# Channel-quarter layout of tokens, h1 and y, stepwise preload of kernel rows, and the first h2 formed from SBUF

**Profiler page.** The page is one execution under the profiler, slowest core; times in us unless marked ns, Lnnn a source line. Parts: engine busy times, 40 slices in busy tenths (PEclk is TensorE's granted clock), DMA queues, the critical chain, the costliest instruction groups (busy, mean ns, idle before and its releaser), DMA issues. The chain is left out here.

```text
span 3231.5 us, 49743 instructions
## 1 busy us (share of the span) xinstructions
PE 3032.8 (94%) x16147; PEld 2547.7 (79%) x16147; DVE 2027.8 (63%) x4337; ACT 1065.6 (33%) x1932; POOL 1224.6 (38%) x1026
## 2 busy tenths in 40 slices
PE   7866389999999999999999999999979999999998
PEld 6766368888888888888888888888758888888887
DVE  6863156556556556556565565565477788778875
ACT  4655233332332332332332332333233323333332
POOL 3930032222222222222223223222246677667755
PEclk8988689999999999999999999999989999999999
DMA  4466911111211211211211211111213322332232
GB/s 131 140 174 190 277 35 29 48 36 28 56 28 28 56 28 28 56 28 28 56 28 28 56 28 34 49 28 43 65 45 84 80 50 59 85 82 54 52 58 32
DMA packets 217017, 203.41 MB, mean 63 GB/s; under 512 B 84523, under 2 KB 194365, under 8 KB 214877
## 3 DMA queue, kind: packets, MB, share of 16 engines
q1 hardware_dynamic: 191910, 177.71, 18.9%
q0 software_dynamic: 23248, 24.33, 5.9%
q10 hardware_dynamic: 1766, 0.20, 0.0%
HBM read 110.05 MB, written 92.14 MB: 63 GB/s over the span
## 5 line engine op out<-in xcount | busy, mean ns | idle before, releaser
L88 PE MATMUL ps_m<-a_hi,w_hi 128*128 128x504 f32 x2048 | 807.5, 394 | 13.0 <-DVE w_lo L858 13.0
L90 PE MATMUL ps_m<-a_hi,w_lo 128*128 128x504 f32 x2048 | 796.1, 389 | 0.0
L89 PE MATMUL ps_m<-a_lo,w_hi 128*128 128x504 f32 x2048 | 795.8, 389 | 0.0
L1009 ACT ACTIVATE relu<-ps_m,rb 128x504 f32<-128x504 f32 x512 | 349.2, 683 | 1221.9 <-PE ps_m L90 1221.9
L978 POOL CAST a_part<-a_rest 128x504 bf16<-128x504 f32 x256 | 206.3, 806 | 1378.0 <-DVE a_rest L1134 1378.0
L88 PEld LDWEIGHTS ps_m<-a_hi,w_hi 128*128 128x128 f32 x2048 | 385.4, 188 | 91.0 <-DVE w_lo L858 13.4
L90 PEld LDWEIGHTS ps_m<-a_hi,w_lo 128*128 128x128 f32 x2048 | 385.1, 188 | 80.2
L89 PEld LDWEIGHTS ps_m<-a_lo,w_hi 128*128 128x128 f32 x2048 | 385.7, 188 | 75.1
L1740 PE MATMUL ps_o<-d_w,d_a_hi 128*128 128x512 f32 x1216 | 429.0, 397 | 0.0
L1131 DVE CAST a_part<-relu 128x504 bf16<-128x504 f32 x256 | 108.3, 423 | 510.3 <-ACT relu L1009 508.7
L1637 ACT ACTIVATE d_relu<-ps_d,d_b 128x512 f32<-128x512 f32 (+1 forms) x320 | 208.5, 665 | 556.0 <-PE ps_d L90 531.1
(11 more groups left out here) (263 smaller groups left out, 4575.5 us busy)
## 6 DMA issues: line engine op xcount, KB each, us to landing
rows_scratch<-rows SPq DMA_DIRECT2D x32, 608.0 KB, 6.6
d_rows<-rows_scratch SPq DMA_DIRECT2D x7, 2432.0 KB, 8.6
w_raw<-in_L_ffn_eW SPq DMA_DIRECT2D x16, 1024.0 KB, 11.4
h_scratch<-xn SPq DMA_DIRECT2D x64, 252.0 KB
c_h<-h_scratch SPq DMA_DIRECT2D x32, 504.0 KB
c_y<-y_scratch SPq DMA_DIRECT2D x32, 504.0 KB
result<-c_h SPq DMA_DIRECT2D x32, 504.0 KB
x_in<-in_x SPq DMA_DIRECT2D x64, 224.0 KB
```

The source lines that it names most:

```text
L88: pe.matmul(out, w_hi, x_hi, start=start, stop=False)
L89: pe.matmul(out, w_hi, x_lo, start=False, stop=False)
L90: return pe.matmul(out, w_lo, x_hi, start=False, stop=stop)
L1009: act.activation(relu[:, t % RELU], ps_m[t % MM][:, 0:GT], ACT.Relu, bias=bias[:, t:t + 1]).then_inc(relu_done, 1)
```

**Timings so far.**

| | us |
|---|---|
| median of 3 runs (lowest, highest) | 3228.9 (3225.23, 3232.39) |
| the profiled execution, its time | 3233.57 |
| the profiled execution, its span | 3231.5 |
| TensorE busy with matmuls | 3032.8 (94%) |
| VectorE, ScalarE, GpSimd busy | 2027.8, 1065.6, 1224.6 |
| data moved by DMA | 203.41 MB, mean 63 GB/s |

**Computes.**

```python
# 1 tokens: a causal 32-tap average, then two projections (one output frame more: T = 126)
s = conv_general_dilated(pad(x), decay_w per channel); h1 = (s @ Wv.T + bv * sum(decay_w)) @ Wo.T + bo
# 2 states: a long convolution over time, one kernel K per channel, on the normalised h1
K = 2 * Re(einsum(C * (exp(dtA) - 1) / A, exp(dtA * l)))
h2 = h1 + causal_conv(layernorm(h1), K) + layernorm(h1) * D
# 3 router and experts on the normalised h2
h = relu(x2 @ rW1 + rb1); h = relu(h @ rW2 + rb2); scales = softmax(h @ rW3 + rb3)
top 2 of 8 experts, capacity int(126 / 8 * 1.25) per sequence and expert
out = h2 + sum(top_k_scale * (relu(x2 @ eW1 + eb1) @ eW2 + eb2))
```

**Change tried.** xn, h1 and y are laid out as four quarters of 64 channels, and inside a quarter by sequence, so that a sequence has 64 adjacent channels there. Normalising writes in place. The states stage takes one quarter per turn, in the order 1, 2, 3, 0; GpSimd issues the store of a finished quarter, and SyncE issues the kernel rows alone, then the first group's h1, w1 and w2. The last quarter is stored at the start of the router stage. The first eight blocks of kernel rows are loaded one by one as the token stage proceeds (after 50, 52, ... 64 pairs have been convolved). The first group's h2 is added from xn in SBUF instead of from y loaded back. The waits before buffers are overwritten become two: the three early quarters stored (`early_gone`) and the last one stored (`left_gone`).

```diff
-BLK = 4
-Y_LEFT = 32
+NQ = 4
+CQ = C // NQ
...
+def quarter(i):
+    return (i + 1) % NQ
...
-    table = bass.AP(scratch["kern"].tensor, (i * HANKEL + s * n) * LPAD, [[1, T], [LPAD, n], [1, P]])
+    table = bass.AP(scratch["kern"].tensor, (quarter(i) * HANKEL + s * n) * LPAD, [[1, T], [LPAD, n], [1, P]])
...
-        normed = xn[:, 0:B * C].rearrange("p (k c b) -> p k c b", c=C, b=BLK)
-        h1 = xn[:, BLK * C:(B + BLK) * C].rearrange("p (b c) -> p b c", c=C)
+        h1 = xn
...
-                        sp.dma_start(h1_dram[:, bass.ds(2 * v, 2), :], h1[:, bass.ds(2 * v, 2), :])\
+                        sp.dma_start(h1_dram[:, :, bass.ds(2 * v, 2), :], h1[:, :, bass.ds(2 * v, 2), :])\
                           .then_inc(h1_stored[k], 16)
...
             for s in range(HANKEL_SLOTS):
+                pool.wait_ge(conv_done, PAIRS - 2 * (HANKEL_SLOTS - s) + 2)
                 load_hankel(pool, scratch, hankel["rows"], hankel["first_in"][s // 4], 0, s)
...
-                    to = normed[:, bass.ds(2 * i + n // BLK, 1), :, n % BLK].rearrange("p o c -> p (o c)")
-                    act.activation(to, b, ACT.Identity, bias=shift[:, n:n + 1], scale=rstd[:, n:n + 1])\
+                    b = xn[:, :, bass.ds(2 * (i * STEP + k) + j, 1), :].rearrange("p q o c -> p q (o c)")
+                    act.activation(b, b, ACT.Identity, bias=shift[:, n:n + 1], scale=rstd[:, n:n + 1])\
...
# states stage, SyncE and GpSimd
-                if i == 1:
-                    sp.dma_start(raw["w1"][:], A["L0_ffn_rW1"].rearrange("(k p) n -> p k n", p=P)).then_inc(raw_in, 16)
-                store((i - 1) * HANKEL, HANKEL, i * UNITS)
+            sp.dma_start(h1_first[:], scratch["h1"][:, :, 0:GB, :]).then_inc(h1_first_in, 16)
+            sp.dma_start(raw["w1"][:], A["L0_ffn_rW1"].rearrange("(k p) n -> p k n", p=P)).then_inc(raw_in, 16)
             sp.wait_ge(toep_ready, TURNS_B * SLOTS)
             for k in range(HC):
                 sp.dma_start(raw["w2"][:, k], A["L0_ffn_rW2"][k * P:(k + 1) * P]).then_inc(raw2_in[k], 16)
-            store((TURNS_B - 1) * HANKEL, C - Y_LEFT - (TURNS_B - 1) * HANKEL, TURNS_B * UNITS - Y_LEFT // CH)
+        @block.gpsimd
+        def _(pool):
+            for i in range(TURNS_B - 1):
+                pool.wait_ge(y_ready, (i + 1) * UNITS)
+                for b in range(0, B, 32):
+                    pool.dma_start(y_dram[:, quarter(i), b:b + 32], xn[:, quarter(i), b:b + 32]).then_inc(y_stored, 16)
...
# states stage, TensorE and ScalarE
-                        last = pe.matmul(ps[n % BANKS][0:T, c, :].rearrange("p (k b) -> p k b", b=BLK),
-                                         toep[:, n * CH + c, :],
-                                         x[:, :, bass.ds(h, 1), :].rearrange("p k o b -> p k (o b)"),
+                        last = pe.matmul(ps[n % BANKS][0:T, c, :], toep[:, h, :],
+                                         xn[:, bass.ds(q, 1), :, h].rearrange("p o b -> p (o b)"),
                                          start=True, stop=True)
...
-                    act.copy(x[:, :, bass.ds(h, CH), :],
-                             ps[n % BANKS][0:T].rearrange("p h (k b) -> p k h b", b=BLK)).then_inc(y_ready, 1)
+                    act.copy(xn[:, bass.ds(q, 1), :, n * CH:(n + 1) * CH].rearrange("p o b h -> p (o b) h"),
+                             ps[n % BANKS][0:T].rearrange("p h b -> p b h")).then_inc(y_ready, 1)
...
# router stage, SyncE
-            sp.dma_start(h1[:], h1_dram[:, 0:GB, :]).then_inc(h1_in, 16)
-            store_left(0)
-            store_left(1)
-            left_gone(sp, 0)
-            sp.dma_start(y[:], y_dram[:, 0]).then_inc(y_in, 16)
+            sp.dma_start(y_dram[:, LAST, 0:FIRST_LEFT], xn[:, LAST, 0:FIRST_LEFT]).then_inc(left_first, 16)
+            for b in range(FIRST_LEFT, B, 32):
+                sp.dma_start(y_dram[:, LAST, b:b + 32], xn[:, LAST, b:b + 32]).then_inc(left_rest, 16)
...
# router stage, GpSimd
-            left_gone(pool, 1)
+            early_gone(pool)
+            pool.wait_ge(left_first, 16)
+            pool.wait_ge(h2_ready, 1)
...
-            left_gone(pool, 5)
             for k in range(0, 6, 2):
                 w2_low(pool, k)
...
# router stage, ScalarE: w1_hi first, then the first relus with w2_hi between them
                     relus(g, 0, range(4))
-                    left_gone(act, 4)
                     w2_high(range(2))
...
             def before():
-                left_gone(act, 2)
+                early_gone(act)
                 act.copy(w["w1_hi"][:], raw["w1"][:]).then_inc(hi_done, 1)
...
# router stage, VectorE
-                dve.tensor_tensor(h2[:], h1[:], y[:].rearrange("p c b -> p b c"), ALU.add).then_inc(h2_ready, 1)
+                by_quarter = h2[:].rearrange("p b (q c) -> p q b c", q=NQ)
+                if isinstance(g, int) and g == 0:
+                    dve.wait_ge(h1_first_in, 16)
+                    dve.tensor_tensor(by_quarter, h1_first[:], xn[:, :, 0:GB, :], ALU.add).then_inc(h2_ready, 1)
+                else:
+                    dve.tensor_tensor(by_quarter, h1[:], y[:], ALU.add).then_inc(h2_ready, 1)
...
                 if not route:
-                    left_gone(dve, 3)
+                    left_gone(dve)
                 splits(g, 0, range(NT))
                 if not route:
-                    left_gone(dve, 5)
                     for k in (1, 3, 5, 6, 7):
                         w2_low(dve, k)
```

More of the change, by code:

```diff
@@ L402, in normalise @@
                     wait_apart(act, norm_ready, i + 1, passed_act)
-                if k % 2 == 0 and k:
-                    wait_apart(act, norm_done, 2 * (i * STEP + k), passed_act)
                 for j in range(2):
                     n = 2 * k + j
-                    b = h1[:, bass.ds(2 * (i * STEP + k) + j, 1), :].rearrange("p o c -> p (o c)")
-                    to = normed[:, bass.ds(2 * i + n // BLK, 1), :, n % BLK].rearrange("p o c -> p (o c)")
-                    act.activation(to, b, ACT.Identity, bias=shift[:, n:n + 1], scale=rstd[:, n:n + 1])\
+                    b = xn[:, :, bass.ds(2 * (i * STEP + k) + j, 1), :].rearrange("p q o c -> p q (o c)")
+                    act.activation(b, b, ACT.Identity, bias=shift[:, n:n + 1], scale=rstd[:, n:n + 1])\
                        .then_inc(norm_done, 1)
@@ L427, in turn @@
                         wait_apart(act, proj_done, v + 1, passed_act)
-                        act.copy(h1[:, bass.ds(2 * v, 2), :], ps_h[k][0:T, :].rearrange("p (b c) -> p b c", b=2))\
+                        act.copy(h1[:, :, bass.ds(2 * v, 2), :], ps_h[k][0:T, :].rearrange("p (b q c) -> p q b c", b=2, q=NQ))\
                            .then_inc(h1_ready, 1)
@@ L536, in turn @@
                         for j in range(2):
-                            b = h1[:, bass.ds(2 * v + j, 1), :].rearrange("p o c -> p (o c)")
+                            b = h1[:, :, bass.ds(2 * v + j, 1), :].rearrange("p q o c -> p q (o c)")
                             dve.bn_stats(stats[:, 2 * k + j, :], b).then_inc(stats_done, 1)
@@ L611, in _, with phase_states @@
             turn(TURNS, conv_=False)
-def phase_states(nc, A, scratch, xn, hankel, raw, raw2_in, y_stored):
+def phase_states(nc, A, scratch, xn, hankel, raw, raw2_in, y_stored, h1_first, h1_first_in):
     CH = 4
@@ L622, in phase_states @@
     SLOTS = UNITS // LD
-    assert UNITS * CH == HANKEL and SLOTS == HANKEL_SLOTS
+    assert UNITS * CH == HANKEL == CQ and SLOTS == HANKEL_SLOTS and TURNS_B == NQ
     y_dram, rows_in, first_in, toep_loaded = scratch["y"], hankel["rows"], hankel["first_in"], hankel["loaded"]
-    x = xn[:, 0:B * C].rearrange("p (k c b) -> p k c b", c=C, b=BLK)
     with ExitStack() as ctx:
@@ L637, in _ @@
         def _(sp):
[L638 to L641, removed]
             for i in range(1, TURNS_B):
@@ L676, in _, with turn @@
         def _(pe):
-            def turn(i):
+            def turn(i, q):
                 for n in range(UNITS):
@@ L683, in turn, with phase_router @@
                     for c in range(CH):
-                        h = (i * UNITS + n) * CH + c
-                        last = pe.matmul(ps[n % BANKS][0:T, c, :].rearrange("p (k b) -> p k b", b=BLK),
-                                         toep[:, n * CH + c, :],
-                                         x[:, :, bass.ds(h, 1), :].rearrange("p k o b -> p k (o b)"),
+                        h = n * CH + c
+                        last = pe.matmul(ps[n % BANKS][0:T, c, :], toep[:, h, :],
+                                         xn[:, bass.ds(q, 1), :, h].rearrange("p o b -> p (o b)"),
                                          start=True, stop=True)
                     last.then_inc(y_done, 1)
-            turn(0)
-            with pe.Fori(1, TURNS_B) as i:
-                turn(i)
+            turn(0, quarter(0))
+            with pe.Fori(1, TURNS_B - 1) as i:
+                turn(i, i + 1)
+            turn(TURNS_B - 1, quarter(TURNS_B - 1))
         @block.scalar
```

(70 more changed lines are left out.)

**Estimate beforehand.** Only three stretches near the start change; TensorE stays busy on the same matmuls behind them. Token stage 12 us, convolution (bound by transfers) 8 us and hand-over 18 us sum to 38 us gained: 3191 us, range 3168 to 3224.

**Outcome.** New time over old: 0.9941, so faster.

The changed kernel takes 3210.11 us in the median (3205.37 to 3215.31), beside 3229.43 us for the kernel before on the same chip (3223.39 to 3236.52). The ratio is 0.9941, with a 95% interval of 0.9925 to 0.9957: faster by about 19 us, where 38 us were forecast. The profiled execution has a span of 3207.8 us.

A forecast was written before the change was run, and what follows sets the result against it.

The forecast's parts named there:

- Two terms: Token stage, 12 us gained, and hand-over to the router, 18 us gained, of the 38 us sum.
- the convolution: Convolution stage, bound by transfers: y leaves in 8 KB runs on GpSimd's queue, kernel rows no longer queue behind; 8 us gained.
- The token stage: Stage before the convolution: spreading the burst of kernel rows, less some cost of 512-byte h1 stores, gains 12 us.
- the spreading of the burst of kernel rows: Token stage: eight blocks (4 MB) loaded over the last fifteen pairs should cost little; part of the 12 us.
- better stores: Convolution: y stored in 8 KB runs instead of 1 KB, on GpSimd's queue; 8 us gained of 40.0 us waiting.
- strongest way to slower: Convolution: operand read at 256 bytes per column may halve matmul pace, 55 us becoming 110; slower by over 0.2%: chance 0.13.
- The 3240 us named for the slow pace: Kernel time expected if the convolution's matmuls at half pace take more than the transfers can hide.
- The hand-over: Convolution's end to router's second layer: first h2 from SBUF saves roughly half of a 35.7 us wait, 18 us.

**Why the prediction was half right.**

The way was right, and the size was twice too large: 38 us were forecast, 19 us measured, within the range. Two terms were too small and one, the convolution, had the wrong sign. That it still came out faster by so much is in part luck: some 13 us come from ScalarE's writes, which the forecast didn't look at.

**The main cause of the outcome.** The change gains about 20 us twice and gives 16 us back. Forming the first h2 from SBUF is worth 20 us: with that part alone undone the kernel took 3230.56 us instead of 3210.11, no faster than before. The token stage is worth 20 us: it ends 20.0 us earlier, and with only its two effective edits made in the kernel before (normalised values written to adjacent elements, kernel rows loaded step by step) that kernel took 3211.47 us, beside 3231.39. The convolution's new operand takes 16 us: with adjacent columns read in its place the changed kernel took 3194.0 us. In ratios, 0.55% and 0.61% gained and 0.52% lost make 0.64%, and 0.59% was measured, so the three account for the change within the noise.

**The token stage: a gain of 12 us forecast, 20 us found, and mostly for another reason.** The forecast credited the spreading of the burst of kernel rows, in which matmuls waited 17.0 us for x. Putting the burst back cost 6.7 us. The larger part was missed: normalising wrote every fourth element, at steps of 16 bytes, and took 831 ns a piece (one sequence) where runs of adjacent elements take 606. With that write alone made adjacent in the kernel before, the token stage ended 14 us earlier and the kernel took 3218.46 us instead of 3231.39. The diff shows the edit plainly, as a change of layout; the row that would have priced it was the mean time of a piece, and it wasn't compared with a piece's 256 elements.

**The convolution: a gain of 8 us forecast, 24.7 us lost. This is the step that failed.** The forecast took the stage to be bound by transfers and credited better stores. With one moving column, the operand's element of one sequence, every 256 bytes, TensorE's records came at 215 ns (93 in 20 us) where they had come at 109 (184 in 20 us), and the stage became bound by TensorE: 114 us. The forecast had named this as its strongest way to slower and priced the matmuls rightly at 110 us; it took the pace to be unlikely and left it out of the sum. That halved pace is the cause, not the transfers: with adjacent columns read in place of the wide step the pace came back. Nor was the credited gain there: at the old pace, with the new stores and queues, the stage took 92 us, no less than the 89.1 before. The 3240 us named for the slow pace were not added up; a stage 24.7 us longer beside the other two terms as forecast gives about 3224 us (an estimate), and the kernel ended at 3210 because those two came to 53 us on their stretches instead of 30. The loss on the stage was 25 us and on the kernel 16, since the transfers went on underneath: with adjacent columns the convolution ended 24 us earlier but the second layer began only 15 us earlier, with the transposes waiting 15.7 us (8.8 in the changed kernel) for a constant held up by stores of y. That kernel's 3194.0 us lies near the 3191 forecast, but not by the forecast's terms: its token stage and hand-over gave more, its convolution nothing.

**The hand-over: 18 us forecast, 32.6 us found.** The mechanism was right: the first h2 starts 0.3 us after the last copy of y where it used to start 32 us after. The forecast let VectorE's splits of the first layer's outputs (into a high and a low part) wait for the last stores, behind the load of w2, and gave half of the gain back for that. They waited only 5.67 us, for ScalarE's relu, which itself waited 6.2 us for a bias load issued behind those stores; from the first h2 to the second layer it took 38 us, where it had taken 39. Part of this is a gift of the slow convolution, which let the stores drain: with the columns adjacent the hand-over took 47.9 us instead of 38.6. That is 23 us less than the 71.1 before, near the 18 us that were forecast for a convolution bound by transfers. Nor is all of the 32.6 us the addition from SBUF: with h1 and y loaded back instead, the hand-over was still 12 us shorter than before.

**What stays open.** Behind the second layer's first matmul the changed kernel's profiled execution is 4.2 us longer than that of before. Runs with the changed layout there lie at 2800.6 to 2804.7 us and runs with the old one at 2797.5 to 2799.5, so perhaps 3 us are real; no run isolates their cause. Nor does a run move the bias loads ahead of the last stores, or tell whether the early quarters left in time because GpSimd issued their stores or because the convolution was slow.

**What to carry to other kernels.**

A layout is chosen for every reader and writer at once: this one made ScalarE's writes and the stores of y more adjacent and paid with TensorE's operand, and a block with pairs of sequences innermost would be the next to try, since pairs ran at full pace (no run tried such a layout). Price each changed access pattern by the mean time of one instruction over its elements, on every engine that touches the tile. And when a stage is bound by transfers, ask what pace its compute needs to stay hidden: here halving it cost 25 us on the stage and 16 on the kernel, because stores drained meanwhile.

**What the runs showed of the hardware.**

What set the pace of these fp32 matmuls (128 moving columns) is whether two or more of the columns lie in one stretch of 16 bytes, not the step as such. One column in 16 bytes ran at half pace, at steps of 16 bytes (222 ns a record) and 256 bytes (215 ns) alike; pairs of columns at a step of 256 bytes ran at 108 ns and columns 8 bytes apart at 110 ns, the pace of adjacent columns (109 ns) and of the four adjacent columns of the kernel before (109 ns). The Trainium skill states such a rule in "Advanced Engine Details and Errata", section "SBUF Cachelines": SBUF has lines of 16 bytes, and two accesses to a line are needed to hide its latency. These runs agree in every case, with four, two and one column to 16 bytes.

The other engines paid for the same step: ScalarE took 831 ns for 256 elements a partition written 16 bytes apart and 606 ns adjacent, and VectorE's addition to h2 of 1,024 elements took 1.97 us with one operand read at that step and 1.23 us without.

A granted clock of 1.00 and a busy time of 20.00 us in 20 say nothing of the pace: the same window held 184 records or 93. The count beside the busy time showed it.
